# One decoder block on one core: convolution taps read from PSUM, an output bias added as a product, q and k's low parts subtracted on VectorE, two more PSUM banks in the feed-forward part, and new orders of the steps

## The diff under test

- The first tap of the convolution is a ScalarE activation with scale and bias, read from the PSUM bank of the projection (before, ScalarE copied the bank to SBUF and VectorE did the tap). The other three taps stay on VectorE and read the bank. The last of them frees the bank, which the copy did before.
- `split_lo` moves from GpSimd to VectorE.
- The output bias is not added to the residual on GpSimd (`add_bo`, gone). It is a fifth product of one row of ones and the bias row in each `wo` job, four more matmuls for each sequence.
- In the feed-forward part the gate and the up product alternate between two pairs of banks, and `fa` between two buffers.
- The lists of all engines are ordered anew.

```diff
     "POOL": """
-        product.4 split_lo.1 product.5 product.6 split_lo.2 product.7 product.8 product.9 product.10 split_lo.3 product.11 product.12 product.13
-        less+.0 less+.1 less+.2 more+.0 more+.1 less+.3 more+.2 more+.3 product.14 add_bo.0 rstd1+.0 product.15 product+.0 product+.1 rstd2.0
-        split_lo+.0 product+.2 product+.3""",
+        product.4 product.5 product.6 product.7 product.8 product.9 product.10 product.11 product.12 less+.0 less+.1 less+.2 more+.0 product.13
+        more+.1 less+.3 product.14 more+.2 more+.3 rstd1+.0 product.15 product+.0 rstd2.0 product+.1 product+.2 product+.3""",
...
-            part(("wo", b, t), k, KC, cut(xnT[:, k, :], t), wvo[:, k, :])
+            if k == 0:
+                part(("wo", b, t), 0, KC + 1, ones[:], bo_r[:])
+            else:
+                part(("wo", b, t), k, KC + 1, cut(xnT[:, k - 1, :], t), wvo[:, k - 1, :])
...
-        for k in range(KC):
-            dve.tensor_scalar(cut(bvr, k), ident[:], 0.0, bv_c[:, k:k + 1], ALU.mult, ALU.add).then_inc(small_done, 1)
+        dve.memset(ones[:], 1.0).then_inc(small_done, 1)
...
+        def split_lo(b, g):
+            dve.wait_ge(hi_done.sem, hi_done.at(b, g + 1))
+            dve.tensor_tensor(qk_lo.bitcast(F32R), qk[:, g % 2, :, :], qk_hi, ALU.subtract).then_inc(lo_done.sem, 1)
...
-            xc, acc = dt[b % 2], du[b % 2]
-            if s == 0:
-                ring_of("xin", b, c).wait_emptied(dve, ("xin", b, c))
-                if c == 0 and b >= 2:
-                    dve.wait_ge(dBu_done, STATE * (b - 1))
-                ins = dve.tensor_scalar(acc[:, c, :], xc[:, c, :], cw_c[:, c, L:L + 1], cb_c[:, c:c + 1], ALU.mult, ALU.add)
+            job, acc = ("xin", b, c), du[b % 2]
+            if s == 1:
+                ring_of(*job).wait_filled(dve, job)
+                tap_done.wait(dve, "tap", b, c)
             else:
                 conv_done.wait(dve, "conv", b, (c, s - 1))
-                ins = dve.scalar_tensor_tensor(out=acc[:, c, s:], in0=xc[:, c, 0:SEQ - s], scalar=cw_c[:, c, L - s:L - s + 1],
-                                               in1=acc[:, c, s:], op0=ALU.mult, op1=ALU.add)
-            ins.then_inc(conv_done.sem, 1)
+            ins = dve.scalar_tensor_tensor(out=acc[:, c, s:], in0=ring_of(*job).bank(job)[:, 0:SEQ - s], scalar=cw_c[:, c, L - s:L - s + 1],
+                                           in1=acc[:, c, s:], op0=ALU.mult, op1=ALU.add)
+            if s < L:
+                ins.then_inc(conv_done.sem, 1)
+            else:
+                ins.then_inc(ring_of(*job).done(job), 1)
...
-            act.activation(dt[b % 2][:, c, :], ring.bank(job), ACT.Copy).then_inc(ring.done(job), 1)
+                act.wait_ge(dBu_done, STATE * (b - 1))
+            act.activation(du[b % 2][:, c, :], ring.bank(job), ACT.Identity, bias=cb_c[:, c:c + 1],
+                           scale=cw_c[:, c, TAPS - 1:TAPS]).then_inc(tap_done.sem, 1)
...
-        def add_bo(b):
-            if b == 0:
-                ring_of("bo", 0, 0).wait_emptied(pool, ("bo", 0, 0))
-            pool.wait_ge(xr_loaded.sem, xr_loaded.at(b, 16))
-            pool.tensor_tensor(x1[:], x1[:], bo_b[:].unsqueeze(1).broadcast_to([P, TT, DIM]), ALU.add).then_inc(bo_added.sem, 1)
-
-        def split_lo(b, g):
-
-            pool.wait_ge(hi_done.sem, hi_done.at(b, g + 1))
-            pool.tensor_tensor(qk_lo.bitcast(F32R), qk[:, g % 2, :, :], qk_hi, ALU.subtract).then_inc(lo_done.sem, 1)
...
+    def gate_bank(m):
+        return ps[:, 4 + 2 * (m % 2), :]
+
+    def up_bank(m):
+        return ps[:, 5 + 2 * (m % 2), :]
...
-                if m > 0:
-                    pe.wait_ge(gate_done.sem, gate_done.at(f, m))
-                else:
+                if m >= 2:
+                    pe.wait_ge(gate_done.sem, gate_done.at(f, m - 1))
+                elif m == 0:
                     gate_done.before(pe, f, MC)
-                products(ps[:, 4, :], [(cut(whi[:, m, 0, :], k), cut(wlo[:, m, 0, :], k)) for k in range(KC)], cols,
+                products(gate_bank(m), [(cut(whi[:, m, 0, :], k), cut(wlo[:, m, 0, :], k)) for k in range(KC)], cols,
                          (wlow, True), True, True).then_inc(gate_filled.sem, 1)
```

More of the change, by code:

```diff
@@ L122 @@
+        k.1.2 k.1.3 v.0.0 v.0.1 turn_state.1.0 turn_state.1.1 v.0.2 v.0.3 v.1.0 v.1.1 v.1.2 v.1.3 v.2.0 v.2.1 v.2.2 v.2.3 v.3.0 v.3.1 v.3.2 v.3.3
+        turn_state.2.0""",
     "DVE": """
-        conv.0.0 conv.0.1 stats1.0 conv.0.2 stats1.1 stats1.2 conv.0.3 conv.1.0 conv.1.1 conv.1.2 conv.1.3 conv.2.0 conv.2.1 conv.2.2 conv.2.3
-        conv.3.0 u.0 conv.3.1 conv.3.2 u.1 conv.3.3 u.2 u.3 CT_out.0 near.0 near.1 near.2 near.3 stats1.3 var1.0 mask.0 mask.1 mask.2 sum.0 sum.1
-        sum.2 mask.3 du.0 du.1 sum.3 du.2 du.3 scan.0.0 scan.0.1 add_state.0.0 scan.1.0 scan.1.1 add_state.0.1 add_state.1.0 add_state.1.1 scan.2.0
@@ L126 @@
-        scan.2.1 add_state.2.0 scan.3.0""",
+        conv.0.1 conv.0.2 conv_end.0 conv.1.1 conv.1.2 conv.2.1 conv_end.1 conv.2.2 conv.3.1 conv.3.2 conv_end.2 u.0 u.1 u.2 conv_end.3 u.3 CT_out.0
+        near.0 near.1 near.2 near.3 mask.0 stats1.0 stats1.1 sum.0 stats1.2 mask.1 sum.1 stats1.3 mask.2 mask.3 du.0 sum.2 sum.3 du.1 var1.0 du.2 du.3
+        scan.0.0 scan.0.1 scan.1.0 add_state.0.0 scan.1.1 add_state.0.1 add_state.1.0 split_lo.0 scan.2.0 add_state.1.1 scan.2.1 scan.3.0
+        add_state.2.0""",
@@ L127 @@
     "ACT": """
-        xin_out.0 xin_out.1 tanh.0 xin_out.2 xin_out.3 tanh.1 tanh.2 tanh.3 xdbl_out.0 dt_out.0 dt_out.1 exp.0 exp.1 dt_out.2 dt_out.3 exp.2 exp.3
-        ln.0 rows1.0 rows1.1 rows1.2 rows1.3 xnT_out.0 xnT_out.1 xnT_out.2 xnT_out.3 q_out.0 decay.0.0 k_out.0 decay.0.1 decay.1.0 decay.1.1
-        split_hi.0 q_out.1 k_out.1 v_out.0 decay.2.0 decay.2.1 v_out.1 v_out.2 decay.3.0 decay.3.1 v_out.3 decay.4.0""",
+        tap.0 tap.1 tap.2 tap.3 tanh.0 tanh.1 tanh.2 tanh.3 xdbl_out.0 dt_out.0 dt_out.1 dt_out.2 dt_out.3 exp.0 exp.1 exp.2 exp.3 ln.0 decay.0.0
@@ L131 @@
+        decay.0.1 rows1.0 rows1.1 rows1.2 rows1.3 xnT_out.0 xnT_out.1 xnT_out.2 decay.1.0 xnT_out.3 q_out.0 k_out.0 decay.1.1 split_hi.0 q_out.1
+        k_out.1 v_out.0 decay.2.0 decay.2.1 decay.3.0 decay.3.1 v_out.1 v_out.2 v_out.3 decay.4.0""",
     "POOL": """
-        rstd1.0 less.0 less.1 more.0 less.2 less.3 more.1 more.2 more.3 product.0 product.1 product.2 split_lo.0 product.3""",
+        less.0 more.0 less.1 less.2 less.3 more.1 more.2 more.3 rstd1.0 product.0 product.1 product.2 product.3""",
@@ L144 @@
[L144 to L151, removed]
@@ new lines @@
+        turn_state.15.1 wo.3.1 wo.3.2 wo.3.3 wo.3.4 y.0.0 y.1.0 xnT+.2.0 xnT+.3.0 q+.0.0 q+.0.1 q+.0.2 y.2.0 q+.0.3 k+.0.0 k+.0.1 turn_state+.0.0
+        k+.0.2 k+.0.3 q+.1.0 y.3.0 q+.1.1 q+.1.2 q+.1.3 k+.1.0 k+.1.1 k+.1.2 k+.1.3 v+.0.0 v+.0.1 v+.0.2 v+.0.3 v+.1.0 g.0.0 g.1.0 v+.1.1
+        turn_state+.0.1 v+.1.2 turn_state+.1.0 g.2.0 v+.1.3 v+.2.0 v+.2.1 v+.2.2 v+.2.3 turn_state+.1.1 v+.3.0 v+.3.1 v+.3.2 turn_state+.2.0 g.3.0
+        v+.3.3""",
+    "DVE": """
+        max.0 max.1 scan.3.1 max.2 max.3 add_state.2.1 add_state.3.0 max.4 max.5 split_lo.1 add_state.3.1 max.6 max.7 scan.4.0 scan.4.1 scan.5.0 max.8
+        add_state.4.0 scan.5.1 recip.0 add_state.4.1 add_state.5.0 max.9 max.10 scale.0 scan.6.0 scan.6.1 max.11 max.12 conv+.0.1 conv+.0.2
+        add_state.5.1 add_state.6.0 conv_end+.0 max.13 scan.7.0 u+.0 conv+.1.1 conv+.1.2 conv_end+.1 max.14 add_state.6.1 max.15 conv+.2.1 split_lo.2
+        conv+.2.2 conv_end+.2 scan.7.1 scan.8.0 scan.8.1 add_state.7.0 max.16 conv+.3.1 conv+.3.2 recip.1 conv_end+.3 max.17 max.18 add_state.7.1 u+.1
+        add_state.8.0 scan.9.0 scan.9.1 max.19 scale.1 add_state.8.1 max.20 u+.2 u+.3 scan.10.0 add_state.9.0 max.21 split_lo.3 scan.10.1
+        add_state.9.1 CT_out+.0 max.22 max.23 add_state.10.0 add_state.10.1 recip.2 max.24 near+.0 max.25 scan.11.0 scan.11.1 near+.1 scan.12.0
+        scan.12.1 near+.2 max.26 add_state.11.0 max.27 mask+.0 mask+.1 mask+.2 add_state.11.1 max.28 add_state.12.0 near+.3 max.29 max.30 mask+.3
+        sum+.0 scan.13.0 scan.13.1 max.31 add_state.12.1 scale.2 recip.3 add_state.13.0 stats1+.0 stats1+.1 stats1+.2 stats1+.3 sum+.1 scan.14.0
+        scan.14.1 sum+.2 var1+.0 sum+.3 add_state.13.1 add_state.14.0 scale.3 add_state.14.1 add_wo.0 scan.15.0 scan.15.1 du+.0 du+.1 du+.2 du+.3
+        add_state.15.0 stats2.0 add_state.15.1 add_wo.1 add_wo.2 stats2.1 scan+.0.0 add_wo.3 stats2.2 stats2.3 var2.0 scan+.0.1 skip.0 skip.1
+        add_state+.0.0 skip.2 skip.3 zs.0 scan+.1.0 zs.1 zs.2 zs.3 gate.0 gate.1 gate.2 gate.3 scan+.1.1 split_lo+.0 add_state+.0.1 add_state+.1.0
+        add.0 scan+.2.0 scan+.2.1 add_state+.1.1 add_state+.2.0 add.1 add.2 add.3 scan+.3.0""",
@@ new lines @@
+    "ACT": """
+        split_hi.1 decay.4.1 exps.0 exps.1 turned.0 turned.1 decay.5.0 q_out.2 exps.2 decay.5.1 exps.3 turned.2 turned.3 exps.4 exps.5 k_out.2
```

(87 more changed lines are left out.)

127 lines of the change are left out of this document (40 added, 87 removed).

## What the kernel has to compute

```python
x = x + attention(layernorm(x), Wq, bq, Wk, bk, Wv, bv, Wo, bo)    # 16 heads of 32, causal, with a linear bias by distance
x = x + mamba(ctx, layernorm(x), ...)                              # the normed rows are the gate z
x = x + ffn(layernorm(x), ...)                                     # 512 -> 1408 -> 512, integer weights

def attention(x, ...):
    q, k, v = (x @ W.T + b split into heads)
    scores = q @ k.T / sqrt(32)                                    # masked above the diagonal, plus the bias by distance
    return (softmax(scores) @ v) @ Wo.T + bo

def mamba(hidden, z, ...):                                         # 512 channels, 16 states, hidden has 256 columns
    x = in_proj_w @ hidden
    x = silu(conv4(x) + conv_b)                                    # causal, 4 taps, one filter for each channel
    dt_low, B, C = split(x_proj_w @ x)
    dt = softplus(dt_proj_w @ dt_low + dt_proj_b)
    for t in range(512):                                           # for each channel and state
        state = state * exp(dt[t] * A) + dt[t] * x[t] * B[t]
        y[t] = sum over states of state * C[t]
    return (y + D * x) * silu(z)

def ffn(x, ...):
    gate, up = silu(x @ ((wq_gate - 128) * s_gate).T), x @ ((wq_up - 128) * s_up).T
    return (gate * up) @ ((wq_down - 128) * s_down).T
```

## Where the time went without the edit

| what | value |
|---|---|
| median of 3 runs | 1311.65 us (1310.95 to 1315.2) |
| profiled execution, its own time | 1308.29 us |
| its span | 1306.3 us |
| PE busy | 1081.8 us (83%) |
| PE weight loads busy | 733.3 us (56%) |
| VectorE (DVE) busy | 1081.8 us (83%) |
| ScalarE (ACT) busy | 626.1 us (48%) |
| GpSimd (POOL) busy | 489.9 us (38%) |
| mean granted clock of TensorE | 0.887 |

### Its profile

How to read it: one execution, slowest core, us unless ns; L and a number is a source line. 1 busy time by engine, 2 the same in 40 slices (tenths; PEclk the granted TensorE clock), 3 DMA queues, 4 the chain that set the end, 5 groups by cost and what they waited for, 6 DMA issues and landing times. The chain is left out here.

```text
span 1306.3 us, 16034 instructions
## 1 busy us (share of the span) xinstructions
PE 1081.8 (83%) x5721; PEld 733.3 (56%) x5721; DVE 1081.8 (83%) x1166; ACT 626.1 (48%) x1295; POOL 489.9 (38%) x163
## 2 busy tenths in 40 slices
PE   5669878879978787898878798987685898989897
PEld 1336555545556455455655545656454677777785
DVE  5589799999999899998999899888899775555644
ACT  2716456654556576256746734675754421111110
POOL 0643424665453258453442944546672000000000
PEclk8779888689989878998888789998886799999999
DMA  6033022011522111144211112444420202020000
GB/s 217 30 79 108 19 64 57 19 57 42 177 73 74 41 43 49 41 111 148 53 52 53 49 41 74 130 110 134 143 84 25 107 1 97 1 81 16 32 33 33
DMA packets 39325, 91.23 MB, mean 70 GB/s; under 512 B 7064, under 2 KB 7340, under 8 KB 36432
## 3 DMA queue, kind: packets, MB, share of 16 engines
q1 hardware_dynamic: 39248, 90.23, 22.9%
HBM read 56.52 MB, written 8.59 MB: 50 GB/s over the span
## 5 line engine op out<-in xcount | busy, mean ns | idle before, releaser
L1236 POOL TENSOR_TENSOR S<-du,Bbc 128x2048 f32<-128x2048 f32 x64 | 304.7, 4767 | 387.5 <-PE ps L755 313.1
L908 DVE TENSOR_TENSOR_SCAN S<-dA,S 128x1024 f32<-128x1024 f32 x128 | 424.4, 3332 | 5.1 <-POOL S L1236 5.1
L755 PE MATMUL ps<-ident,S 128*128 128x128 f32 x1024 | 169.3, 314 | 92.0 <-DVE S L908 50.4
L755 PEld LDWEIGHTS ps<-ident,S 128*128 128x128 f32 x1024 | 134.8, 161 | 152.5 <-DVE S L908 74.7
L1132 ACT ACTIVATE dA<-dt,A_c 128x511 f32<-128x511 f32 x256 | 166.1, 712 | 50.7 <-DVE S L908 47.8
L921 DVE SCALAR_TENSOR_TENSOR yT<-ps,CT,yT 128x512 f32<-128x512 f32 x240 | 169.2, 740 | 22.1 <-PE ps L755 20.0
L1110 ACT ACTIVATE probs<-ps,nmax 128x128 f32<-128x128 f32 (+3 forms) x256 | 132.0, 523 | 91.5 <-DVE nmax L899 91.1
L1390 PE MATMUL ps<-xhi,whi 128*128 128x512 f32 x352 | 143.4, 407 | 15.9 <-DVE fa L1486 12.6
L1390 PE MATMUL ps<-xlo,whi 128*128 128x512 f32 x352 | 142.2, 404 | 0.0
L724 PE MATMUL ps<-ident,probs 128*128 128x128 f32 x640 | 103.2, 304 | 38.1 <-ACT probs L1110 38.0
L899 DVE TENSOR_REDUCE nmax<-ps 128x2 f32<-128x256 f32 (+3 forms) x128 | 101.0, 811 | 37.2 <-PE ps L715 37.0
(11 more groups left out here) (128 smaller groups left out, 1735.2 us busy)
## 6 DMA issues: line engine op xcount, KB each, us to landing
heads<-parts SPq DMA_DIRECT2D x192, 128.0 KB
Bbc<-b_rows SPq DMA_DIRECT2D x64, 256.0 KB, 3.4
weights<-in_ffn_w SPq DMA_DIRECT2D x11, 768.0 KB, 5.5
rows<-in_x SPq DMA_DIRECT2D x4, 1024.0 KB, 5.4
wvo<-in_WvT SPq DMA_DIRECT2D x4, 1024.0 KB, 5.0
residual<-in_x SPq DMA_DIRECT2D x4, 1024.0 KB, 5.5
wvo<-in_WoT SPq DMA_DIRECT2D x4, 1024.0 KB, 8.4
x_dram<-residual SPq DMA_DIRECT2D x4, 1024.0 KB, 4.1
```

The source lines that it names most:

```text
L755: mm = pe.transpose(cut(ps[:, 6 + t % 2, :], c), cut(S[:, G % SRING, c, :], t), ident[:])
L908: dve.tensor_tensor_scan(flat(S[:, G % SRING, c, :]), flat(dA[:, G % 2, c, :]), flat(S[:, G % SRING, c, :]), 0.0, ALU.mult, ALU.add).then_ ...
L1236: pool.tensor_tensor(S[:, G % SRING, :, :], du[b % 2][:], Bbc[:, G % BRING, :].unsqueeze(1).broadcast_to([P, KC, SEQ]), ALU.mult).then_inc ...
```

## Measured

Change in run time: -5.4%.

The changed kernel takes 1242.67 us (median of 4 runs, 1238.88 to 1245.75) where the kernel before takes 1313.43 us (4 runs). The ratio is 0.946, with a 95% interval of 0.942 to 0.950: some 70 us less. The forecast was 1295 us, 17 less than the 1311.65 us that was known then.

A forecast was written before the change was run, and what follows sets the result against it. VectorE was taken to bound the first part and TensorE the second; 10 us from the first part plus 7 from the second minus 3 for bias products gave 14 us saved: 1295 us, range 1274 to 1316.

The forecast's parts named there:

- VectorE sets the pace of the first part and TensorE that of the second: Whole kernel: VectorE busy 224.6 us in a stretch of 240 of the first part, TensorE 260.2 of 280 in the second.
- VectorE's own list grows by some 5 us: First part: VectorE gains subtractions of about 22 us, loses the first tap's 12.7 and about 4 on other taps.
- long scans come from GpSimd's running at the same time: First part: scans average 3332 ns against about 2250 at shortest; 138 us of excess over 128 scans put down to GpSimd.
- The step from there to a price: First part: 138 us excess against GpSimd's 490 us busy time, about 0.28 us lost for each one.
- moving the subtraction and the bias off GpSimd relieves VectorE: First part: 51.9 and 24.1 us of two-operand work leave GpSimd, worth up to 21 us to VectorE, counted as 15.
- the bias products are mostly hidden: First part: about 10 us of TensorE work in all, mostly hidden, costing about 3 us in the last sequence.
- a shorter path through the subtraction might ease VectorE's waits for scores: First part: the shorter path through `split_lo` could give a little more than the 14 us sum.
- the second pair of banks gives 7 us in the feed-forward part: Second part: lifts TensorE's 12.6 us wait for `fa`; 7 counted, since down products await h's low part some 2 us later.
- The strongest way to end slower: First part: three taps hold the shared bank, TensorE waits, scores come late, 22 us of subtractions unrelieved: about 1325 us; slower 0.17.

## Looking back

### Why the prediction was wrong

The main cause of the measured gain: in the changed kernel GpSimd's products hardly run any more beside VectorE instructions that read two operands from SBUF. A scan issued while a product ran stood still until the product's end, and took up to 6.6 us instead of 2.26. So it went for 38 scans of the kernel before and for two of the changed one. VectorE's time above the usual lengths fell from 187 to 34 us, with the same 64 products of 4.7 us. It takes two parts of the change at once. The new lists (the order of the steps on each engine) put the products beside maxima, additions and convolution taps; and the taps read PSUM, so that they can stand there. With the whole convolution as before, all four taps on VectorE and from SBUF, and everything else as in the changed kernel, the kernel took 1300.0 us instead of 1242.7. With nothing but the new lists the kernel before took 1317.5 us at best instead of 1309.0, and with everything of the change but the new lists it took 1356.0.

The steps of the prediction, one by one:

- That VectorE sets the pace of the first part and TensorE that of the second: right for the kernel before. With the products cut to a few columns there, 148 us of VectorE's excess, its time above the usual lengths, went and the kernel became 148 us shorter. Under the new lists it is only a part of the account, since VectorE also waits more.
- That VectorE's own list grows by some 5 us: near enough. The subtractions cost 19.3 us (22 forecast), the first tap's 12.7 us went, and the other taps fell from 39.7 to 35.7 us; about 3 us more.
- That long scans come from GpSimd's running at the same time: right. **The step from there to a price is the one that failed.** The excess was spread over GpSimd's busy time at 0.28 us for each one, so that only work taken off GpSimd could lower it, by 15 us. But an excess is made by placement and not by busy time. The products' 302.6 us stayed, and their collisions with scans fell from 115 to 6 us. The term was 15 us and the excess fell by 154. The new lists were in the diff, and the prediction put them at nothing, without a reason.
- That moving the subtraction and the bias off GpSimd relieves VectorE, the reason given for the 15 us: a small part of the gain, and of about the size forecast. In the kernel before, 17.4 us of the scans' excess lay beside these two. With the subtraction back on GpSimd the kernel took 1247.3 us, with the bias back there 1248.6, against 1242.7. What was left out is the 115 us beside the products.
- That the bias products are mostly hidden, and cost about 3 us in the last sequence: it fits. Without them, and with the additions back on GpSimd, the kernel was not faster, and the end of the last sequence was 2.5 us shorter (77.1 us instead of 79.6). Their cost wasn't measured without the additions.
- That a shorter path through the subtraction might ease VectorE's waits for scores: these waits doubled, from 37.0 to 76.8 us.
- That the second pair of banks gives 7 us in the feed-forward part, since the down product would wait next: mis-sized. It gave 12.9 us (283.8 to 270.9). That the lists have no part in it is shown by the other kernels: those with one pair took 281.7 to 284.1 us there, those with two 270.5 to 271.0, with the old lists as with the new. TensorE's idle time before its gate and up products fell from 15.9 to 3.3 us. The new wait for the low part of h is there, but small: the idle time before the down products rose from 0.2 to 3.7 us. The other 4 us are TensorE's busy time, 260.2 us before and 256.3 after, at a granted clock of 0.97 and 0.99, which the prediction didn't count.
- The strongest way to end slower, that TensorE stands behind the one bank that the taps hold: it was weighed with 1325 us. Everything of the change in the old order took 1356.0 us. There TensorE's projections waited 33.3 us for the taps, where they wait 12.2 in the changed kernel. That kernel also had its convolution steps moved and its collisions back, so how much of its time is the bank isn't separated.

Where did the rest of the 154 us go? VectorE's busy time ahead of the feed-forward part fell from 909.0 to 769.3 us, by 140, but that stretch only from 1022.5 to 967.2, by 55. VectorE's idle time in it rose from 113.6 to 197.9 us. What it waits for, in the kernel before and then in the changed one (who waited for whom: us in total, times, longest); nmax is the maximum over the scores, yT the addition of a turned state:

```profile
DVE nmax L899 <- PE ps L715: 37.0, 28, 3.8
DVE yT L921 <- PE ps L755: 20.0, 33, 2.4
...
DVE nmax L905 <- PE ps L719: 76.8, 49, 7.8
...
DVE yT L927 <- PE ps L759: 39.6, 43, 3.9
```

A part of it is in the last sequence, whose list is another one: its attention pairs took 139.3 us instead of 119.0 with 13 us less VectorE work. The same view for that stretch, its wait for scores before and then the three longest of the changed kernel; behind it the engines' busy times in it, before and changed:

```profile
DVE nmax L899 <- PE ps L715: 14.3, 7, 3.8
...
POOL S L1238 <- PE ps L759: 59.7, 8, 15.9
DVE nmax L905 <- PE ps L719: 42.9, 18, 7.8
ACT probs L1121 <- DVE nmax L905: 32.9, 14, 6.3
```

```profile
821.00:940.00 119.00, 97.71 (x768) 72.24 (x766) 100.53 (x86) 78.60 (x197) 65.08 (x23) 0.94 0.42 125
748.00:888.00 140.00, 109.16 (x792) 81.13 (x791) 88.12 (x90) 83.61 (x211) 54.03 (x23) 0.85 0.38 115
```

In the changed kernel no engine is full, and VectorE waits 42.9 us for scores, where it waited 14.3 in the same stretch before. The list does it: with the old lists this stretch took 119.0 us in the kernel before and 124.7 with everything else changed, and with the new lists 139 to 148 us in all five kernels that have them, the one with nothing but the new lists among them. So the new last list pays for its freedom from collisions with waits. Why the scores come late, and whether maxima stand in this list ahead of work that could go, is not shown.

The Trainium skill, "SBUF — State Buffer", section "Who interferes with whom", says that a VectorE instruction with two SBUF inputs contends with a GpSimd instruction that reads SBUF, that the one issued first keeps the shared ports for its whole length, and that a VectorE instruction with at most one SBUF input outside the two-port modes does not contend. The traces agree: the scan issued 2.83 us ahead of a product's end took 4.98 us instead of 2.26, and the 48 taps with one operand in PSUM took 750 ns at most, the 21 that began beside a product too, where the same taps from SBUF took up to 4.8 us in the kernel before and 5.0 under the new lists. The section also counts tensor_scalar among the instructions that can enter a two-port mode and so contend; with the convolution put back, the first tap from SBUF, with one tensor operand, took 1317 ns in the mean and up to 4.7 us where its usual length is 538 ns, which agrees.

### What to carry to other kernels

Where one instruction has a mean far above its shortest, split its time by what ran beside it before giving the excess a price: here 46 of 128 scans held nearly all of it. Such an excess isn't a rate on the other engine's busy time; an order can remove it with no work removed, so lists in a diff have to be read for what they set side by side. And what it gives back need not be time: the new lists also brought waits, so 154 us less excess were 70 us less time. Here taps that take one operand from PSUM could stand beside GpSimd's products at their usual length; the new order and such taps were worth nothing singly and 5% together.

### What the runs showed of the hardware

- Of a scan and a product, the one that comes second stands still for the rest of the other. In the kernel before, 38 scans that began during a product ended 2.14 to 2.15 us after it, and 12 products that began more than 0.1 us before a scan's end ended 4.30 to 4.35 us after it. It was mostly VectorE that paid: the products' median was 4.55 us and the longest took 6.54, 17 us above their shortest length in sum, while scans reached 6.6 us, nearly three times their 2.26, with 115 us of excess beside products.
- TensorE's granted clock rose with the rest: 0.86 to 0.89 in the repeated sequences of the kernel before, 0.94 in the changed one, and 0.94 to 0.97 with small products. The clock has two levels, 1.2 and 2.4 GHz. It stood at the lower one for 298 us of the kernel before, 215 of the changed one and 134 of the one with small products. Turning a state block of 128 columns took 314 ns in the mean before and 300 after. What part of the gain is the clock's own can't be told from these runs.
